# The second convolution of a graph kernel by a Fourier transform of length 136, in three phases

### What does this kernel compute?

```python
h = relu(layernorm(x)); x = x + L0(h, adj)
h = relu(layernorm(x)); x = x + L1(h, adj)
h = relu(layernorm(x)); x = x + L2(h, adj)
h = relu(layernorm(x)); x = x + L3(h, adj)

def L0(x, mask):
    xc = transpose(x, (0, 2, 1))
    h = relu(bn1(conv1d(xc, conv1_w, 0)))      # one tap
    h = bn2(conv1d(h, conv2_w, 8))             # conv2_w: 128 x 128 x 17
    x_conv = transpose(relu(h + xc), (0, 2, 1))
    s = x @ w_se.T + b_se
    A = exp(-squared_distances(s)) * mask
    x_nmp = A @ relu(x @ w_msg.T + b_msg)
    return gru(concat(x_conv, x_nmp), x)
```

### Which lines change?

The one loop becomes three. The convolution of length 128 with 17 taps is made as a cyclic one of length 136, with a real transform (68 pairs of a cosine and a sine wave).

- First: norm 0, the transpose, conv1 and its ReLU for each group, then the spectra of the four graphs, and of four input channels' taps, by matmuls in plain float32 with the wave matrices. All spectra and filters stay in SBUF. h0 is stored to DRAM.
- Second: 34 steps of four waves (two pairs). Each wave's spectrum of all 128 graphs is the stationary operand, and the filters with their negated copy are the moving one, each split into high and low parts, read with a stride of 136 elements. The products are stored to DRAM.
- Third: all other layers, group by group, in turns with lags up to 5. h0, x and the products come back from DRAM, and the inverse transform is eight plain float32 matmuls per group.

The parity tiles (c1, pair, odd_conv) and their operations go away. The low part of h0 is now made by POOL and one of the four scalings of `hidden` too, and the wave matrices are made by VectorE at the start.

```diff
-            def odd_conv_taps(out, steps):
-
-                for k in steps:
-                    a = k - REACH + 1
-                    nodes = slice(BEFORE - 2 + a, BEFORE + HALF + a)
-                    last = split_product(out, "conv2", tap(2 * a - 1), c1_hi[:, PER:2 * PER, nodes],
-                                         c1_lo[:, PER:2 * PER, nodes], start=(k == 0), stop=(k == 2 * REACH - 1))
...
+            def wave_products(out, x_hi, x_lo, w_hi, w_lo, first):
+
+                for q in range(2):
+                    cosines, sines = 2 * q, 2 * q + 1
+                    if first and q == 0:
+                        for wave, block, place in ((cosines, 1, 0), (sines, 0, 1)):
+                            pe.matmul(out[:, place, :], x_hi[:, wave, :], w_hi[:, q, block, :], start=(place == 0), stop=False,
+                                      skip_group_check=True)
+                            pe.matmul(out[:, place, :], x_hi[:, wave, :], w_lo[:, q, block, :], start=False, stop=False,
+                                      skip_group_check=True)
+                            last = pe.matmul(out[:, place, :], x_lo[:, wave, :], w_hi[:, q, block, :], start=False, stop=True,
+                                             skip_group_check=True)
+                        continue
+                    tile = out[:, 2 * q:2 * q + 2, :]
+                    for wave, blocks in ((cosines, slice(1, 3)), (sines, slice(0, 2))):
+                        pe.matmul(tile, x_hi[:, wave, :], w_hi[:, q, blocks, :], start=(q == 0 and wave == cosines), stop=False,
+                                  skip_group_check=True)
+                        pe.matmul(tile, x_hi[:, wave, :], w_lo[:, q, blocks, :], start=False, stop=False,
+                                  skip_group_check=True)
+                        last = pe.matmul(tile, x_lo[:, wave, :], w_hi[:, q, blocks, :], start=False, stop=(wave == sines),
+                                         skip_group_check=True)
                 return last
 
-            def even_conv_taps(out, steps):
...
-                g = t.back(5)
-                if g.real:
+                    pe.wait_ge(c1_ready, g.upto())
+                    pe.wait_ge(filters_0_ready, g.upto(-5))
+                    for b in range(2):
+                        last = pe.matmul(two_graphs(bank[4])[:, b, :], c1n[g % 2][:, 2 + b, :], waves_in[:, :], start=(b == 0), stop=True,
+                                         skip_group_check=True)
+                    last.then_inc(spectrum_1_done, 1)
+                    if g.past(1): pe.wait_ge(spectrum_0_ready, g.upto(1))
+                    for b in range(2):
+                        last = pe.matmul(two_graphs(bank[0])[:, b, :], c1n[g % 2][:, 0 + b, :], waves_in[:, :], start=(b == 0), stop=True,
+                                         skip_group_check=True)
+                    last.then_inc(spectrum_0_done, 1)
+                g = t.back(4)
...
+                    per_graph(bank[7], lambda b: h_first[g % 3][:, b, :], lambda b: conv1_scaled[:, :]).then_inc(conv1_done, 1)
...
+                    for b in range(2):
+                        last = pe.matmul(two_graphs(bank[4])[:, b, :], taps[g % 3][:, 0 + b, :], tap_waves[0:TAPS, :], start=(b == 0), stop=True,
+                                         skip_group_check=True)
...
+                    pe.wait_ge(xs_lo_ready, g.upto())
+                    pe.wait_ge(minus_hi_ready, g.upto())
+                    pe.wait_ge(minus_lo_ready, g.upto())
+                    if g.past(2): pe.wait_ge(y_sin_ready, g.upto(2))
+                    wave_products(bank[6 + g.n % 2], xs_hi[g % 3], xs_lo[g % 3], ws_hi[g % 3], ws_lo[g % 3], g.first).then_inc(y_done, 1)
...
+                    per_graph(bank[2], lambda b: y_main[g % 2][:, b, :], lambda b: waves[:, :], stop=False)
...
+                    per_graph(bank[2], lambda b: y_rest[g % 2][:, b, :], lambda b: waves_rest[:, :], start=False).then_inc(conv2_done, 1)
...
+                    act.activation(spectrum[:, PER * g.n + 2:PER * g.n + 4, :], two_graphs(bank[4]), ACT.Copy).then_inc(spectrum_1_ready, 1)
...
+                    act.activation(ws_hi[g % 3][:, :, 0:2, :], filters[:, :, 4 * g.n:4 * g.n + 4].rearrange("p o (q s) -> p q s o", s=2), ACT.Copy).then_inc(ws_hi_ready, 1)
+                    act.activation(xs_hi[g % 3][:, :, :], spectrum[:, :, 4 * g.n:4 * g.n + 4].rearrange("p g c -> p c g"), ACT.Copy).then_inc(xs_hi_ready, 1)
+                    act.activation(ws_hi[g % 3][:, :, 2, :], filters[:, :, 4 * g.n:4 * g.n + 4].rearrange("p o (q s) -> p q s o", s=2)[:, :, 0, :], ACT.Copy, scale=-1.0).then_inc(minus_hi_ready, 1)
...
+                    act.activation(y_out[g % 3][:, 0:2, :], bank[6 + g.n % 2][:, 0:2, :], ACT.Copy).then_inc(y_cos_ready, 1)
...
+                    dve.tensor_tensor(c1n[g % 2][:, :, :], bank[7][:, :, :], conv1_bias[:, :].unsqueeze(1).to_broadcast([P, PER, P]), ALU.add).then_inc(c1_summed, 1)
...
+                    dve.tensor_copy(y_out[g % 3][:, 2:4, :], bank[6 + g.n % 2][:, 2:4, :]).then_inc(y_sin_ready, 1)
+                g = t.back(0)
+                if g.real:
+                    dve.wait_ge(ws_hi_ready, g.upto())
+                    dve.tensor_tensor(ws_lo[g % 3][:, :, 0:2, :], filters[:, :, 4 * g.n:4 * g.n + 4].rearrange("p o (q s) -> p q s o", s=2),
+                                      ws_hi[g % 3][:, :, 0:2, :].bitcast(F32), ALU.subtract).then_inc(ws_lo_ready, 1)
+                    dve.wait_ge(xs_hi_ready, g.upto())
+                    dve.tensor_tensor(xs_lo[g % 3][:, :, :], spectrum[:, :, 4 * g.n:4 * g.n + 4].rearrange("p g c -> p c g"),
+                                      xs_hi[g % 3][:, :, :].bitcast(F32), ALU.subtract).then_inc(xs_lo_ready, 1)
...
+                    pool.tensor_scalar(ws_lo[g % 3][:, :, 2, :], ws_lo[g % 3][:, :, 0, :].bitcast(F32), -1.0, None, ALU.mult).then_inc(minus_lo_ready, 1)
...
-                    pool.tensor_tensor(pair_lo[:, :, REACH:REACH + HALF], pair[:, :, :],
-                                       pair_hi[:, :, REACH:REACH + HALF].bitcast(F32), ALU.subtract).then_inc(pair_lo_ready, 1)
...
+                    pool.tensor_tensor(h0_lo[g % 2][:, :, :], h0[g % 3][:, :, :], h0_hi[g % 2][:, :, :].bitcast(F32), ALU.subtract).then_inc(h0_lo_ready, 1)
```

More of the change, by code:

```diff
@@ L98, with __init__, turns, graph_layers @@
 class Turn:
-    def __init__(self, n):
+    def __init__(self, n, of):
         self.n = n
+        self.of = of
     def back(self, lag):
[L104 to L112, removed]
+        return Group(self.n - lag, self.of)
+def turns(turn, of, last):
+    for n in range(of + last):
+        turn(Turn(n, of))
+def graph_layers(nc, d_x, d_adj, d_adj_rows, d_weights, d_split, d_columns, d_rows, d_taps, d_h0, d_y, d_out):
     with ExitStack() as ctx:
@@ L169, in row, with __init__ @@
             return rows[:, ROW[name], :].unsqueeze(1).to_broadcast([P, PER, P])
-        x_in = ring("x_in", 4)
+        class Norm:
+            def __init__(self, name):
+                self.stats = sb(f"{name}_stats", [P, PER, 6])
+                self.moments = sb(f"{name}_moments", [P, PER, 2])
+                self.scale = sb(f"{name}_scale", [P, PER])
+        norm0, norm1, norm2, norm2b, norm3 = (Norm(f"norm{n}") for n in ("0", "1", "2", "2b", "3"))
+        conv1_scaled = sb("conv1_scaled", [P, P])
@@ new lines, in graph_layers @@
+        with ExitStack() as made_first:
+            tables = early(made_first, "tables", [P, 6, 2, WAVES + 1])
+            times, angle, square_angle, turn_count, sine, cosine = (tables[:, n, :, :] for n in range(6))
+            waves_out = early(made_first, "waves_out", [P, LENGTH])
+        with ExitStack() as both:
+            spectrum = early(both, "spectrum", [P, GRAPHS, LENGTH])
+            filters = early(both, "filters", [P, P, LENGTH])
+            with ExitStack() as one:
+                x_first, h_first = early_ring(one, "x_first", 3), early_ring(one, "h_first", 3)
+                h0n, c1n = early(one, "h0n", [P, PER, P]), early_ring(one, "c1n", 2)
+                taps = early_ring(one, "taps", 3, [TAPS, PER, P])
+            with ExitStack() as two:
+                y_out = early_ring(two, "y_out", 3)
+                xs_hi, xs_lo = early_ring(two, "xs_hi", 3, dtype=F32R), early_ring(two, "xs_lo", 3, dtype=F32R)
+                ws_hi, ws_lo = early_ring(two, "ws_hi", 3, [P, 2, 3, P], F32R), early_ring(two, "ws_lo", 3, [P, 2, 3, P], F32R)
@@ new lines, in _, with turn3 @@
+            turns(turn2, STEPS, 0)
+            pe.wait_ge(y_cos_ready, STEPS)
+            pe.wait_ge(y_sin_ready, STEPS)
+            def turn3(t):
+                g = t.back(2)
+                if g.real:
+                    pe.wait_ge(message_ready, g.upto())
+                    pe.wait_ge(masked_ready, g.upto())
+                    per_graph(bank[7], lambda b: message[g % 2][:, b, :], lambda b: masked[:, b, :]).then_inc(nmp_done, 1)
+                g = t.back(3)
+                if g.real:
```

(114 more changed lines are left out.)

1253 lines of the change are left out of this document (635 added, 618 removed).

### What does the profiler show before the change?

How to read it: one execution, slowest core, us unless ns; L and a number is a source line. 1 busy time by engine, 2 the same in 40 slices (tenths; PEclk the granted TensorE clock), 3 DMA queues, 4 the chain that set the end, 5 groups by cost and what they waited for, 6 DMA issues and landing times.

```text
span 1225.9 us, 23727 instructions
## 1 busy us (share of the span) xinstructions
PE 1177.7 (96%) x8412; PEld 1095.9 (89%) x8412; DVE 1076.2 (88%) x3107; ACT 871.5 (71%) x2022; POOL 719.8 (59%) x718
## 2 busy tenths in 40 slices
PE   2999999999999999999999999999999999999876
PEld 2899999999999999999999999999999999999765
DVE  3479999999999999999999999999999999989985
ACT  1556877777787777787777778777777877777764
POOL 4346655666665665666566666556666656656441
PEclk9999999999999999999999999999999999999988
DMA  4010011100111110111110011111011111000000
GB/s 158 10 42 29 2 35 35 36 6 31 35 36 36 36 35 1 36 35 36 36 36 19 17 36 36 36 35 36 2 35 35 36 36 36 27 2 27 18 18 18
DMA packets 19270, 38.08 MB, mean 31 GB/s; under 512 B 2256, under 2 KB 2256, under 8 KB 19024
## 3 DMA queue, kind: packets, MB, share of 16 engines
q1 hardware_dynamic: 19152, 36.57, 9.1%
HBM read 28.18 MB, written 8.39 MB: 30 GB/s over the span
## 4 chain that ended last, share of the span: by engine, by line
PE 93%; DVE 4%; POOL 1%; DMA 1%; issue 1%; ACT 1%; SPq 0%; DVEq 0%; POOLq 0%
PE bank L355 23%; PE bank L372 20%; PE bank L373 20%; PE bank L374 20%; PE bank L361 6%; PE bank L476 1%; PE bank L366 1%; PE bank L480 1%; DMA rows<-in_rows_dram 1%; DVE h2nn L1096 1%; DVE hom L882 0%; POOL silu L1147 0%; DVE norm_stats L937 0%; DVE silu L1004 0%; POOL norm_scale L1232 0%
## 5 line engine op out<-in xcount | busy, mean ns | idle before, releaser
L372 PE MATMUL bank<-c_hi,weights_hi 128*128 128x256 f32 (+1 forms) x544 | 156.8, 288 | 0.0
L373 PE MATMUL bank<-c_lo,weights_hi 128*128 128x256 f32 (+1 forms) x544 | 156.6, 288 | 0.0
L374 PE MATMUL bank<-c_hi,weights_lo 128*128 128x256 f32 (+1 forms) x544 | 156.5, 288 | 0.0
L355 PE MATMUL bank<-weights,silu 128*128 128x128 f32 x1024 | 134.5, 281 | 11.8 <-DVE silu L1004 11.8
L355 PEld LDWEIGHTS bank<-weights,silu 128*128 128x128 f32 x1024 | 126.2, 197 | 13.7 <-DVE silu L1004 13.1
L708 ACT ACTIVATE c<-bank,bn_bias,bn_scale 128x512 f32<-128x512 f32 x32 | 24.9, 778 | 136.4 <-PE bank L374 136.4
L1225 POOL TENSOR_SCALAR deg_scale<-row_sum 128x4 f32<-128x4 f32 x32 | 72.8, 2276 | 61.2 <-ACT adj_rows L776 54.8
L372 PEld LDWEIGHTS bank<-c_hi,weights_hi 128*128 128x128 f32 x544 | 102.8, 189 | 3.0 <-issue 0.2
L373 PEld LDWEIGHTS bank<-c_lo,weights_hi 128*128 128x128 f32 x544 | 102.8, 189 | 2.6
L374 PEld LDWEIGHTS bank<-c_hi,weights_lo 128*128 128x128 f32 x544 | 103.1, 189 | 0.0
L1207 POOL TENSOR_TENSOR rms_scale<-mean_square,minus_half 128x4 f32<-128x4 f32 x32 | 32.6, 1019 | 114.6 <-DVE mean_square L1122 114.6
(11 more groups left out here) (244 smaller groups left out, 4517.2 us busy)
## 6 DMA issues: line engine op xcount, KB each, us to landing
x_in<-in_x_dram SPq DMA_DIRECT2D x32, 256.0 KB, 3.4
adj<-in_adj_dram SPq DMA_DIRECT2D x32, 256.0 KB, 3.5
adj_rows<-in_adj_rows_dram SPq DMA_DIRECT2D x32, 256.0 KB, 3.1
out_dram<-result SPq DMA_DIRECT2D x32, 256.0 KB, 2.1
perceptron<-in_split_dram SPq DMA_DIRECT2D x1, 1088.0 KB, 9.9
perceptron<-in_split_dram SPq DMA_DIRECT2D x1, 944.0 KB, 5.4
weights<-in_weights_dram SPq DMA_DIRECT2D x1, 640.0 KB, 6.4
rows<-in_rows_dram SPq DMA_DIRECT2D x1, 256.0 KB, 7.8
```

Of the source, the lines that this page charges most:

```text
L355: last = pe.matmul(out[:, b, :], lhs(b), rhs(b), start=start and b == 0, stop=stop, skip_group_check=True)
L372: pe.matmul(out, a_hi, hi, start=start, stop=False, skip_group_check=True)
L373: pe.matmul(out, a_hi, lo, start=False, stop=False, skip_group_check=True)
L374: return pe.matmul(out, a_lo, hi, start=False, stop=stop, skip_group_check=True)
```

### How fast was the old version?

| | |
|---|---|
| median of 3 runs | 1228.41 us (1225.43 to 1229.88) |
| profiled execution | 1227.63 us, span 1225.9 us |
| TensorE (PE) busy | 1177.7 us, 96% |
| VectorE (DVE) busy | 1076.2 us, 88% |
| ScalarE (ACT) busy | 871.5 us, 71% |
| GpSimd (POOL) busy | 719.8 us, 59% |
| chain that ended last | PE 93%, DVE 4%, the rest 3% |
| mean granted clock of TensorE | 0.992 |

### What was expected?

TensorE paced the old kernel; VectorE was to pace the third loop. Setup 30, first loop 148, second 124 and third 990 with fill and drain sum to 1292 us; predicted 1290, 8 times in 10 between 1220 and 1370.

### Faster or slower?

The edit cost 3.9% of the run time.

The changed kernel takes 1274.21 us (median of 4 runs, 1273.05 to 1280.7) against 1227.01 us for the one before: ratio 1.0393, 95% interval 1.0351 to 1.0434. It is slower by 47 us. The profiled execution took 1273.05 us, with a span of 1271.3 us.

What follows compares the result with a forecast made beforehand.

Steps and rivals of the forecast that it cites:

- the reason that the loops run one after another: Whole changed kernel: the three loops run in sequence, so most of the 719 us saved on TensorE is lost; slower, chance 0.80.
- the wrong price of the convolution: Second convolution of the old kernel: 78 wide matmuls per group, 2496 in all, at 288 ns each, 719 us of TensorE.
- the two wrong prices in the second loop: Second loop, each step: TensorE 3.5 us for 12 matmuls at 288 ns, ACT near 2 us.
- TensorE was said to fall to about 15 us per group: Third loop: without the convolution's wide matmuls TensorE needs about 15 us per group, so VectorE sets the pace.
- VectorE was said to set the turn there: Third loop: VectorE's work falls from 33.3 to about 28 us; with gaps, 29.5 to 30 us a turn, 950 us.
- The first loop at 4.3 us a turn, 148 us: First loop, 32 turns: TensorE and VectorE about 3.8 us each, taken as 4.3 a turn, plus 10 for the fill.
- The second loop was said to go at TensorE's 3.5 us a step: Second loop, 34 steps: 12 matmuls at 288 ns each, ACT and VectorE near 2 us each, 124 us with the fill.
- Fill and drain at 40 us: Third loop: 40 us for fill and drain beyond its 950 us of turns, where engines already run loose.
- The 719 us saved are mostly lost: Whole kernel: TensorE's saving is mostly lost as loops run in sequence, the first two leaving VectorE little used.

### Why the prediction came out right, and where its steps failed

The forecast was slower, 1290 us in a range of 1220 to 1370; 1274 us were measured. The direction and the size came out, and so did the reason that the loops run one after another. Several of its prices were wrong, and that they did not spoil the sum is in part luck: the wrong price of the convolution did not enter it, because the third loop was priced by VectorE's work, and the two wrong prices in the second loop went opposite ways.

- **Main cause, as measured.** The kernel became slower because two new loops of 240 us run one after another ahead of the old one, and what leaves that one gives back only 211 us. A turn shrinks by 6.58 us, from 36.07 to 29.49: the convolution's matmuls were 9.5 us of it by their starts, and the inverse transform brings back 2.3. The two new loops, transforms and products, take 133.7 and 106.3 us with nothing of the third beside them, and setup, fill and drain grow by 15. Of the second loop, 43 us are the stride of 544 bytes with which it reads: with spectra and filters laid out by wave the kernel took 1231.0 us against 1274.2, only half a per cent more than the old kernel.
- **The old convolution's price was taken at 288 ns a matmul, 719 us.** This step failed. That is the duration; matmuls of 256 columns start 0.118 to 0.125 us apart, so 2496 cost about 304 us. With 15 of 78 left out per group the old kernel fell by 41 us, and TensorE's busy time by 1.6 us a turn, 0.11 us each. The Trainium skill, "TensorE: Matmul & The Clock Gate", has for bfloat16 at full clock (398 + N)/2.4 ns for a single matmul of N columns (section "Single matmul latency"), and back-to-back ones start N/2.4 + about 2.5 ns apart (section "Wait — 56ns, not 53.3ns?"). An estimate for 256 columns from these figures is 272 and 109 ns. The trace agrees in kind for these float32r matmuls: 285 to 288 ns and 118 to 125 ns.
- **TensorE was said to fall to about 15 us per group in the third loop.** This step failed for the same reason: about 15 is what a turn of 36.2 us leaves when 78 matmuls at 288 ns, 22.5 us, go and the inverse transform comes in; by their starts the 78 are 9.5 us. It is busy for 768 of 798 us there, 28.4 us of a turn of 29.49.
- **VectorE was said to set the turn there, at 28 us busy and 29.5 to 30 in all.** The size is right, 28.8 busy and 29.49. The reason is not the whole: with five of its operations narrowed, about 2.3 us, the turn was still 29.33 us; with 2.3 us of TensorE's work out, 29.47; with both, 29.3, where each of the two engines idles for about 2.7 us. So neither one's work holds the turn. The trace shows a chain through all the engines in their fixed order instead; which of its links sets the turn stays open.
- **The first loop at 4.3 us a turn, 148 us.** Slightly too dear: turns are 3.91 us, 133.7 us in all, and TensorE is busy for 129.7 of them.
- **The second loop was said to go at TensorE's 3.5 us a step, 124 us, with ACT near 2 us.** This step failed: it named the wrong engine. TensorE needs about 1.4 us for 12 matmuls (12 distances of 0.12) and is busy for 58.7 of 106.3 us. ACT sets the step of 2.96 us and is busy for 100.3; its strided reads of 512 elements start 1.05 us apart (and last 1.56 to 1.62), against 0.52 us (0.62 to 0.63) once they read with unit stride. Too dear a TensorE and too cheap an ACT made the sum near, which is luck. The Trainium skill, "SBUF — State Buffer", section "Door 1: The DMA port swizzle (why `[64,N]` ≈ `[32,N]`)", says that SBUF has lines of 16 bytes, and that each access that crosses to a new one pays. These distances, twice as long at a stride of 544 bytes, agree.
- **Fill and drain at 40 us.** Too cheap: 59 us were measured beyond the 32 turns, at granted clocks of 0.89 and 0.87.
- **"The 719 us saved are mostly lost, because phases one and two leave VectorE unused".** Only 304 us were there to lose. That three loops one after another cost their full time is shown by the windows. That VectorE is little used in the first two is not so: it was busy for 94.9 of 133.7 us and 87.6 of 106.3. Whether the third loop could run beside them no run tried.

### What carries over to other kernels?

Price a matmul in a dense stream by the distance between starts, not by its mean duration; where three groups of a page alternate, their busy sums overlap, and a sum that exceeds the engine's busy time says so. Before work is moved into a loop of its own, count that loop in full against what the shared loop gives back (here 240 us against 211), and look at how its tiles are laid out for the engine that reads them. In a software pipeline with fixed orders on every engine, an engine that is busy for 96 or 98% need not be the limit: cut its work and see.

### What did the runs show of the hardware that was not expected?

- Taking work from TensorE made a kernel slower. With 13 matmuls of 512 columns (3.0 us a turn) left out in front of f32 products, TensorE idled 2.93 us, the granted clock went from 1.00 (2.4 GHz) to 0.50 (1.2 GHz) for about 3.5 us, and the kernel took 1317.2 us instead of 1274.2. With 2.3 us left out at other places the clock stayed at 1.00 and the kernel took 1270.7 us. The low clock's price was seen within one execution, with five operations of VectorE narrowed as well: most turns had a gap of 2.7 us, the low clock behind it and 30.6 us; three had the gap, a clock of 1.00 and 29.33 us. In the old kernel, 69 of 78 convolution matmuls left out gave a gap of 4.5 us, a clock of 0.93 on average and only 1221.5 us. The Trainium skill, "TensorE: Matmul & The Clock Gate", section "What's actually happening", says that the clock gate goes by how busy the array has been of late; these gaps agree, though a like gap was not followed by the low clock every time.
- A read with a stride of 544 bytes cost ACT twice as much, 1.05 us from start to start for 512 float32 elements instead of 0.52. Its duration says less: at the same stride it grew from 1.11 to 1.89 us within the loop. VectorE's durations were 1.12 to 1.17 us instead of 0.68 to 0.70. On the writing side, a stride of 512 bytes took ACT 0.63 to 0.67 us for 272 elements instead of 0.40 (from start to start 0.41 to 0.44 instead of 0.27 to 0.30).
- Operations of one engine overlap in the profile, TensorE's matmuls above all: 256 columns last 0.285 to 0.288 us and start 0.12 us apart, 512 columns 0.40 and 0.23.
